# Expert down product with the slots as the stationary operand, in a two-layer mixture-of-experts and attention block

## The chip, the cores and the metric

One core of a Trainium2 chip runs the whole program. The metric is the device time of one execution in microseconds (us). The program has 128 "slots" of dense matrix work, and TensorE (PE), ScalarE (ACT), VectorE (DVE), GpSimd (POOL) and the DMA queues share it by semaphores.

## The reference, cut to what matters

The block is x + 0.5 FFN(LN x), then attention on LN x, then the FFN again with the same weights. x has 2048 tokens of 128 channels. Everything is float32. In the FFN every token goes through a shared expert (hidden width 1024), and the two best of 8 routed experts (hidden width 512) take it too, at most 320 tokens for each expert:

```
capacity = int(1.25 * T / E)                     # T = 2048, E = 8: 320
dispatch = argsort(~sel, axis=1)[:, :capacity]   # the first 320 tokens that chose expert e
xg = xf[dispatch]                                # [8, 320, 128]
gate = silu(einsum('ech,ehi->eci', xg, rg))      # rg, ru: [8, 128, 512]
up = einsum('ech,ehi->eci', xg, ru)
eout = einsum('eci,eih->ech', gate * up, rd)     # rd: [8, 512, 128]
contrib = eout * (w * valid)[..., None]
routed = zeros_like(xf).at[dispatch.reshape(-1)].add(contrib.reshape(-1, h))
shared = silu(x @ sg) * (x @ su) @ sd
return shared + routed
```

## The kernel before, in words

**Slots.** The dense work of one FFN layer is a list of units. A shared unit is one chunk of 512 tokens through the shared expert (8 slots; in layer 0 one of them is cut into two pieces of 4). An expert unit is one routed expert with its 320 token rows (4 slots). A slot is one tile of 128 hidden channels. There are 64 shared slots and 64 expert slots (16 expert units of 4) in the two layers. In slot n, `gate_up` (L419) makes the gate and the up product, three matmuls each (high and low parts of both operands, L438 to L440), in `psG` and `psU`. `silu` on ACT (L646) and `hidden` on DVE (L739) turn them into `Hd`, 128 hidden channels by 512 or 320 tokens. Two slots later `down` (L461) multiplies `Hd` with a tile of `wd` and sums over the unit's slots in `psD[u % 2]`.

**The two forms of `down`.** In a shared unit `Hd` is the stationary operand, in four blocks of 128 tokens, and `wd` moves (L476): the product has the tokens in its rows. In an expert unit `wd` is stationary and the 320 columns of `Hd` move, in a single matmul (L479): the product has the channels in its rows, and must be transposed before it can be scattered by token:

```
mm = pe.matmul(psD[u % 2][:, 0:N], wd[:, ht * P:(ht + 1) * P], Hd[:, n % H_RING, 0:N],
               start=(k == 0), stop=(k == tiles - 1))
```

Both operands are float32, and each float32 matmul of this kind stands in the trace as two weight loads and two matmul records. A transpose stands as one of each.

**From the product to memory, for each expert unit.** ACT copies `psD` to `oT` (`out_copy`, L675). PE transposes `oT` in three blocks of 128, 128 and 64 tokens into `psM[1]` (`out_turn`, L539). DVE multiplies the rows by the gate weights into `yw` (L877). POOL then issues three indirect DMAs that add the rows to the table `sums` in DRAM (`add_outputs`, L1036). When all experts of a layer have landed, SP reads `sums` back (L399), and DVE adds it to `X` (`add_sums`, L883 and L884).

**The order of the work.** It is written out by hand, in half slots. Tables (L22 to L83) place the routing, the attention and the splits of the weights; for the units a loop places the out steps: `out_copy` in the second half of slot last + 2, `out_turn` in the first half of slot last + 3. On PE a slot is `gate_up(n)`, then the first half's entries, then `down(n - 2)`, then the second half's. So the transposes stand between `gate_up(last + 3)` and `down(last + 1)`. Before an expert's first slot its rows are gathered (L382) and transposed the other way (`gathered`, L532), the last of its three blocks having 64 rows. `down_bank_read` (L443) makes PE wait until the unit two back has been read out of its bank of `psD`.

Of the kernel before, what the change touches and what calls it, by code (L numbers as in the profile page):

```python
# [13 lines left out]
P = 128  # L14
# [71 lines left out]
def macaron_block_kernel(nc, x, w_gate_up, w_down, w_attn, w_router, consts, out):  # L86
# [21 lines left out]
    CAP = max(int(1.25 * T / E), 1)  # L108
# [11 lines left out]
    BLOCKS = [(j * P, min(P, CAP - j * P)) for j in range((CAP + P - 1) // P)]  # L120
# [11 lines left out]
    RAW_RING, XG_RING, YW_RING, H_RING, XA_RING = 4, 6, 3, 3, 3  # L132


    SHARED, EXPERT = "shared", "expert"
# [6 lines left out]
    units, slots, first_slot, last_slot = [], [], {}, {}  # L142
    for l in range(LAYERS):
        for kind, i in order[l]:
            u = len(units)
            units.append((kind, l, i))
            base, tiles = i[1:] if kind == SHARED else (HT_SHARED + i * HT_EXPERT, HT_EXPERT)
# [11 lines left out]
    def at(engine, half_slot, name, arg):  # L159
        stages[engine].setdefault(half_slot, []).append((name, arg))  # L160

    for engine in (PE, ACTE, DVE):
        for u, (kind, l, i) in enumerate(units):
            if kind == SHARED:
                at(engine, 2 * (last_slot[u] + 2) + 1, "out_add", u)
            else:
                at(engine, 2 * (last_slot[u] + 2) + 1, "out_copy", u)
                at(engine, 2 * (last_slot[u] + 3), "out_turn", u)
                at(engine, 2 * first_slot[u] - (2 if (l, i) == (0, 0) else 3), "gathered", (l, i))
    for engine, table in ((PE, TENSOR_STAGES), (ACTE, SCALAR_STAGES), (DVE, VECTOR_STAGES)):  # L170
        for half_slot, name, arg in table:
# [3 lines left out]
    with ExitStack() as ctx:  # L175
        def sb(name, shape, dt=F32):
            return ctx.enter_context(nc.sbuf_tensor(name, shape, dt))

        def pb(name, shape):
            return ctx.enter_context(nc.psum_tensor(name, shape, F32))  # L180

        def sem(name):
            return ctx.enter_context(nc.semaphore(name))
# [6 lines left out]
        ident, block_mask = cst[:, 0:P], cst[:, P:2 * P]  # L190
# [10 lines left out]
        warm = sb("warm", [P, TPC])  # L201
# [6 lines left out]
        wd = sb("wd", [P, HT * P])  # L208
# [4 lines left out]
        xT_lo = sb("xT_lo", [P, T], F32R)  # L213
        S = sb("S", [P, 2, C])
        Hd = sb("Hd", [P, H_RING, C])
        oT = sb("oT", [P, CAP])
        xg = sb("xg", [P, XG_RING, NB, ROW])
        xgT_hi = sb("xgT_hi", [P, 2, CAP], F32R)
        xgT_lo = sb("xgT_lo", [P, 2, CAP], F32R)
# [3 lines left out]
        yw = sb("yw", [P, YW_RING, NB, H])  # L223
# [21 lines left out]
        place = sb("place", [P, TPC, E])  # L245
# [21 lines left out]
        psD = [pb(f"psD{i}", [P, C]) for i in range(2)]  # L267
        psM = [pb(f"psM{i}", [P, C]) for i in range(2)]
# [12 lines left out]
        msq_done, rms_pow = sem("msq_done"), sem("rms_pow")  # L281
        wr_hi_done, wr_done = sem("wr_hi_done"), sem("wr_done")
        gu_done, silu_done, hidden_done, down_done = sem("gu_done"), sem("silu_done"), sem("hidden_done"), sem("down_done")
        out_copied, out_turned = sem("out_copied"), sem("out_turned")
        out_read, logits_read, ranks_read = sem("out_read"), sem("logits_read"), sem("ranks_read")
        kq_read, attn_added = sem("kq_read"), sem("attn_added")
        dve_step, pool_step = sem("dve_step"), sem("pool_step")
# [20 lines left out]

        def tiles_of(c):
            return slice(c * TPC, (c + 1) * TPC)  # L310

        def experts_before(u):
            return sum(kind == EXPERT for kind, _, _ in units[:u])

        def gidx(l, e):
            return l * E + e

        def scatter_landed(eng, g):
            eng.wait_ge(scattered[g % YW_RING], 16 * NB * (g // YW_RING + 1))
# [89 lines left out]
        def _(pe):  # L409
            reader = [None, None]  # L410

            def take(bank, *read):

                if reader[bank]:
                    pe.wait_ge(*reader[bank])
                reader[bank] = read
                return psM[bank]

            def gate_up(n):  # L419
                u, k, tiles, ht, N = slots[n]  # L420
                kind, l, i = units[u]
                if n >= 2:
                    pe.wait_ge(hidden_done, n - 1)
                if l == 0 and (kind == EXPERT or i[0] == 0):
                    pe.wait_ge(lo_split, ht // HPP + 1)
                if k == 0:
                    if kind == SHARED:
                        pe.wait_ge(xT_lo_done, l * CHUNKS + i[0] + 1)
                    else:
                        pe.wait_ge(xg_lo_done, gidx(l, i) + 1)  # L430
                if kind == SHARED:
                    tokens = slice(i[0] * C, (i[0] + 1) * C)
                    hi, lo = xT_hi[:, tokens], xT_lo[:, tokens]
                else:
                    hi, lo = xgT_hi[:, gidx(l, i) % 2, :], xgT_lo[:, gidx(l, i) % 2, :]
                for half, ps in ((0, psG[n % 2]), (1, psU[n % 2])):
                    o = (2 * ht + half) * P
                    pe.matmul(ps[:, 0:N], wgu_hi[:, o:o + P], hi, start=True, stop=False)  # L438
                    pe.matmul(ps[:, 0:N], wgu_hi[:, o:o + P], lo, start=False, stop=False)  # L439
                    mm = pe.matmul(ps[:, 0:N], wgu_lo[:, o:o + P], hi, start=False, stop=True)  # L440
                mm.then_inc(gu_done, 1)

            def down_bank_read(u):  # L443
                if u >= 2:
                    if units[u - 2][0] == SHARED:
                        pe.wait_ge(out_read, u - 1)
                    else:
                        pe.wait_ge(out_copied, experts_before(u - 1))

            down_unit = [-1]  # L450

# [9 lines left out]
            def down(n):  # L461
                u, k, tiles, ht, N = slots[n]
                down_unit[0] = u
                pe.wait_ge(hidden_done, n + 1)
                if k == 0:
                    down_bank_read(u)
                if u == 0 and k == 0:
                    pe.wait_ge(down_in[0], 16)
                if units[u][0] == EXPERT and k == 0:
                    pe.wait_ge(down_in[1], 16)  # L470
                if units[u][0] == SHARED:


                    for t in range(TPC):
                        tokens = slice(t * P, (t + 1) * P)
                        mm = pe.matmul(psD[u % 2][:, tokens], Hd[:, n % H_RING, tokens], wd[:, ht * P:(ht + 1) * P],  # L476
                                       start=(k == 0 and t == 0), stop=(k == tiles - 1), skip_group_check=True)
                else:
                    mm = pe.matmul(psD[u % 2][:, 0:N], wd[:, ht * P:(ht + 1) * P], Hd[:, n % H_RING, 0:N],  # L479
                                   start=(k == 0), stop=(k == tiles - 1))  # L480
                mm.then_inc(down_done, 1)

            def transpose(q):
# [43 lines left out]
            def gathered(le):  # L527
# [3 lines left out]
                for j, (r0, n) in enumerate(BLOCKS):  # L531
                    mm = pe.transpose(ps[:, r0:r0 + n], xg[0:n, g % XG_RING, j, 0:H], ident[0:n, 0:n])  # L532
                mm.then_inc(xg_turned, 1)

            def out_turn(u):
                ps = take(1, out_read, u + 1)
                pe.wait_ge(out_copied, experts_before(u + 1))
                for j, (r0, n) in enumerate(BLOCKS):
                    mm = pe.transpose(ps[0:n, j * P:(j + 1) * P], oT[:, r0:r0 + n], ident)  # L539
                mm.then_inc(out_turned, 1)  # L540

            def a_turn(c):
                ps = take(0, xaT_done, c + 1)
# [49 lines left out]
            def a_out(c):  # L593
                ps = take(0, attn_added, c + 1)
                pe.wait_ge(mix_sb, c + 1)
                for t in range(TPC):
# [1 line left out]
                                   mix[:, t * BPC // TPC, :], start=True, stop=True)  # L598
                mm.then_inc(attn_ps, 1)

            do = dict(warm=warm, transpose=transpose, route=route, rank=rank, gathered=gathered, out_turn=out_turn,
                      a_turn=a_turn, a_gram=a_gram, a_gq=a_gq, a_kq=a_kq, a_pv=a_pv, a_mix=a_mix, a_out=a_out)

            for n in range(FIRST, LAST + 1):
# [10 lines left out]
        def _(act):  # L615
# [51 lines left out]
                act.wait_ge(xg_turned, g + 1)  # L667
                act.copy(xgT_hi[:, g % 2, :], psM[0][:, 0:CAP]).then_inc(xg_hi_done, 1)

            def out_copy(u):  # L670
                N = slots[last_slot[u]][4]
                act.wait_ge(down_done, last_slot[u] + 1)
                if experts_before(u):
                    act.wait_ge(out_turned, experts_before(u))
                act.copy(oT[:], psD[u % 2][:, 0:N]).then_inc(out_copied, 1)  # L675

            def a_turn(c):
                act.wait_ge(xa_turned, c + 1)
                if c >= XA_RING:
# [23 lines left out]
            def a_mix(c):  # L703
                small(c, mix_ps, 1, mix, mix_sb, attn_ps)

            do = dict(split=split, apply=apply, a_apply=a_apply, transpose=transpose, gate=gate, gathered=gathered, out_copy=out_copy,
                      a_turn=a_turn,
                      a_gram=a_gram, a_gq=a_gq, a_exp=a_exp, a_pv=a_pv, a_mix=a_mix)
            for n in range(FIRST, LAST + 1):
# [8 lines left out]
        def _(dve):  # L718
# [148 lines left out]
                    .then_inc(out_read, 1)  # L867
                dve.wait_ge(out_read, u + 1)

            def out_turn(u):  # L870

                g = gidx(*units[u][1:])
                dve.wait_ge(out_turned, experts_before(u + 1))
                if g >= YW_RING:
                    scatter_landed(dve, g - YW_RING)
                for j, (r0, n) in enumerate(BLOCKS):
                    ins = dve.tensor_scalar(yw[0:n, g % YW_RING, j, :], psM[1][0:n, j * P:(j + 1) * P],  # L877
                                            wsl[0:n, g % XG_RING, j:j + 1], None, ALU.mult)
                ins.then_inc(out_read, 1)

# [63 lines left out]
            def start(_):  # L944
# [8 lines left out]
                dve.tensor_tensor(wr_parts[:, 0, 1], wr[:], wr_parts[:, 0, 0].bitcast(F32), ALU.subtract).then_inc(wr_done, 1)  # L953

            do = dict(start=start, split=split, ln=ln, ln_var=ln_var, rms=rms, apply=apply, transpose=transpose, best=best, choose=choose,
                      rank=rank, place=place_rows, gathered=gathered, out_add=out_add, out_turn=out_turn, combine=combine, finish=finish,
                      a_stats=a_stats, a_var=a_var, a_kq=a_kq, a_own=a_own, a_exp=a_exp, a_norm=a_norm, a_out=a_out)
            dve.memset(ones[:], 1.0).then_inc(ones_set, 1)
            dve.memset(zeros[:], 0.0).then_inc(dve_const, 1)
# [128 lines left out]
```

## Time and profile before

| what | value |
|---|---|
| runs | 317.71 us (median of 3; 316.88 to 318.72) |
| the profiled execution, its own time | 316.35 us |
| its span, first to last instruction | 314.5 us |
| TensorE: matmul busy | 291.5 us, 93% of the span |
| TensorE: weight loads busy | 252.0 us |
| VectorE, ScalarE, GpSimd busy | 194.8, 125.1, 136.2 us |
| mean granted TensorE clock | 0.992 |

The profile is one execution. The records of matmuls overlap, since the engine is pipelined and their ends are modelled: what a matmul costs is the distance to the next start, and the chain of waits gives that distance. The profiled execution itself took 1.36 us less than the median of the runs. Idle time of an engine that is not on the chain costs nothing.

### The profile page before, as it was taken

The page shows a single profiled execution, that of the slowest core. Times are in us where ns is not written, and L with a number is a line of the kernel's source. Part 1 is how long each engine was busy: PE and PEld are TensorE (multiplying, and loading weights), DVE is VectorE, ACT ScalarE, POOL GpSimd, SP SyncE. Part 2 cuts the span into 40 slices and gives each one's busy share as a digit, 9 for nine tenths or more (in the row PEclk, how much of TensorE's full clock was granted, in tenths as well). Part 3 has the DMA queues.
Part 4 walks back from the last instruction along what each step waited for, and adds up shares of the span by engine and source line. Part 5 has one row for each costly group of instructions (what it writes and reads, how often), then busy time and mean ns, then how long its engine had stood idle before and what let it go on. Part 6 is the DMA issues. An engine that isn't in the chain of part 4 may idle for free.

```text
span 314.5 us, 5410 instructions
## 1 busy us (share of the span) xinstructions
PE 291.5 (93%) x1788; PEld 252.0 (80%) x1788; DVE 194.8 (62%) x710; ACT 125.1 (40%) x282; POOL 136.2 (43%) x156
## 2 busy tenths in 40 slices
PE   0699999999999999997989999999999999999990
PEld 0579878888888888977777999888898888888880
DVE  4998465456766673387769688754344566553464
ACT  2583432334553443226643544342233434334220
POOL 5677777600344433323023377777600334443300
PEclk9999999999999999999999999999999999999996
DMA  7957953222459600162000011110050020101067
GB/s 205 294 150 255 365 169 107 67 65 87 124 138 280 225 25 21 39 185 67 2 1 2 9 46 42 44 36 3 3 131 0 23 63 22 31 29 28 21 179 221
DMA packets 32987, 29.91 MB, mean 95 GB/s; under 512 B 3841, under 2 KB 26552, under 8 KB 32832
## 3 DMA queue, kind: packets, MB, share of 16 engines
q1 hardware_dynamic: 29088, 24.03, 26.2%
q0 software_dynamic: 3584, 5.34, 5.6%
q8 instruction: 14, 0.23, 0.3%
q10 hardware_dynamic: 288, 0.20, 0.3%
q14 instruction: 13, 0.11, 0.1%
HBM read 16.27 MB, written 14.89 MB: 99 GB/s over the span
## 4 chain that ended last, share of the span: by engine, by line
PE 67%; POOL 9%; issue 9%; DVE 8%; DMA 4%; ACT 1%; SPq 1%; POOLq 0%; DVEq 0%
PE psD L479 11%; PE psD L476 10%; POOL rows L1024 8%; PE psG L438 7%; PE psG L440 6%; PE psU L438 6%; PE psG L439 6%; PE psU L440 6%; PE psU L439 6%; PE psM L532 2%; PE psM L539 2%; DVE stat L750 2%; DMA X<-x 1%; PE psM L597 1%; PE psM L557 1%
## 5 line engine op out<-in xcount | busy, mean ns | idle before, releaser
L646 ACT ACTIVATE S<-psG 128x512 f32<-128x512 f32 (+1 forms) x128 | 66.2, 517 | 132.8 <-PE psU L440 132.6
L739 DVE TENSOR_TENSOR Hd<-S,psU 128x512 f32<-128x512 f32 (+1 forms) x128 | 74.6, 584 | 68.5 <-ACT S L646 62.0
L1036 POOL DMA_INDIRECT sums<-yw,home x48 | 45.4, 946 | 94.4 <-DVE yw L877 84.6
L1024 POOL DMA_INDIRECT rows<-XN,place_u x64 | 63.6, 994 | 22.7 <-issue 17.8
L476 PEld LDWEIGHTS psD<-wd,Hd 128*128 128x128 f32 x512 | 65.2, 191 | 3.4
L476 PE MATMUL psD<-wd,Hd 128*128 128x128 f32 x512 | 67.7, 276 | 0.0
L479 PE MATMUL psD<-Hd,wd 128*128 128x320 f32 x128 | 44.8, 432 | 0.0
L438 PE MATMUL psG<-xT_hi,wgu_hi 128*128 128x512 f32 x64 | 32.3, 505 | 1.0 <-DVE Hd L739 0.4
L438 PE MATMUL psG<-xgT_hi,wgu_hi 128*128 128x320 f32 x64 | 31.9, 499 | 0.0
L995 POOL TENSOR_TENSOR rstd<-var_eps,mhalf 128x4 f32<-128x4 f32 x11 | 12.6, 1149 | 38.2 <-DVE var_eps L760 38.1
L440 PE MATMUL psG<-xT_hi,wgu_lo 128*128 128x512 f32 x64 | 25.7, 402 | 0.0
L438 PE MATMUL psU<-xT_hi,wgu_hi 128*128 128x512 f32 x64 | 25.7, 402 | 0.0
L439 PE MATMUL psG<-xT_lo,wgu_hi 128*128 128x512 f32 x64 | 25.6, 400 | 0.0
L440 PE MATMUL psU<-xT_hi,wgu_lo 128*128 128x512 f32 x64 | 25.4, 397 | 0.0
L439 PE MATMUL psU<-xT_lo,wgu_hi 128*128 128x512 f32 x64 | 25.3, 396 | 0.0
L877 DVE TENSOR_SCALAR yw<-psM,wsl 128x128 f32<-128x128 f32 (+1 forms) x48 | 13.8, 342 | 12.8 <-PE psM L539 12.8
L479 PEld LDWEIGHTS psD<-Hd,wd 128*128 128x128 f32 x128 | 21.1, 188 | 0.3
L440 PE MATMUL psU<-xgT_hi,wgu_lo 128*128 128x320 f32 x64 | 19.8, 309 | 0.0
L439 PE MATMUL psU<-xgT_lo,wgu_hi 128*128 128x320 f32 x64 | 19.8, 309 | 0.0
L440 PE MATMUL psG<-xgT_hi,wgu_lo 128*128 128x320 f32 x64 | 19.8, 309 | 0.0
L438 PE MATMUL psU<-xgT_hi,wgu_hi 128*128 128x320 f32 x64 | 19.7, 309 | 0.0
L439 PE MATMUL psG<-xgT_lo,wgu_hi 128*128 128x320 f32 x64 | 19.7, 308 | 0.0
(129 smaller groups left out, 472.2 us busy)
## 6 DMA issues: line engine op xcount, KB each, us to landing
raw<-w_gate_up SPq DMA_DIRECT2D x20, 256.0 KB, 2.8
sums<-zeros SPq DMA_DIRECT2D x16, 256.0 KB, 4.1
sums<-sums SPq DMA_DIRECT2D x16, 256.0 KB, 3.4
rows<-init_row SPq DMA_DIRECT2D x2, 1320.0 KB, 9.7
xg<-rows SPq DMA_DIRECT2D x16, 132.0 KB, 2.4
wd<-w_down SPq DMA_DIRECT2D x1, 2048.0 KB, 10.0
rows<-XN,place_u POOLq DMA_INDIRECT x64, 2.3
out<-X SPq DMA_DIRECT2D x4, 256.0 KB, 3.2
```

Of the source, the lines that this page charges most:

```text
L438: pe.matmul(ps[:, 0:N], wgu_hi[:, o:o + P], hi, start=True, stop=False)
L439: pe.matmul(ps[:, 0:N], wgu_hi[:, o:o + P], lo, start=False, stop=False)
L440: mm = pe.matmul(ps[:, 0:N], wgu_lo[:, o:o + P], hi, start=False, stop=True)
L476: mm = pe.matmul(psD[u % 2][:, tokens], Hd[:, n % H_RING, tokens], wd[:, ht * P:(ht + 1) * P], start=(k == 0 and t == 0), stop=(k == tiles ...
L479: mm = pe.matmul(psD[u % 2][:, 0:N], wd[:, ht * P:(ht + 1) * P], Hd[:, n % H_RING, 0:N], start=(k == 0), stop=(k == tiles - 1))
L532: mm = pe.transpose(ps[:, r0:r0 + n], xg[0:n, g % XG_RING, j, 0:H], ident[0:n, 0:n])
L646: act.activation(S[:, n % 2, 0:N], psG[n % 2][:, 0:N], ACT.Silu).then_inc(silu_done, 1)
L739: dve.tensor_tensor(Hd[:, n % H_RING, 0:N], S[:, n % 2, 0:N], psU[n % 2][:, 0:N], ALU.mult)\
L877: ins = dve.tensor_scalar(yw[0:n, g % YW_RING, j, :], psM[1][0:n, j * P:(j + 1) * P], wsl[0:n, g % XG_RING, j:j + 1], None, ALU.mult)
L995: then(pool.tensor_tensor(rstd[:, k, ts], var_eps[:, k, ts], mhalf[:], ALU.pow))
L1024: pool.indirect_dma_start(out=rows_dram[l], out_offset=bass.IndirectOffsetOnAxis(ap=place_u[:, l, k, c * TPC + t:c * TPC + t + 1], axis=0) ...
L1036: pool.indirect_dma_start(out=sums_dram[l], out_offset=bass.IndirectOffsetOnAxis(ap=home[0:n, g % XG_RING, j:j + 1], axis=0), in_=yw[0:n, ...
```

## The change

In an expert unit `down` now takes `Hd` as the stationary operand in three blocks (128, 128 and 64 tokens), and `wd` moves, as in a shared unit. The product has the tokens in its rows. `out_copy` (ACT), `out_turn` (PE) and the tile `oT` go. The weighing step stays on DVE under the name `out_weigh`, reads `psD` and waits for `down_done`; its place in the table is half a slot earlier. The wait of PE for a bank of `psD` is on `out_read` for every kind of unit.

```diff
             else:
-                at(engine, 2 * (last_slot[u] + 2) + 1, "out_copy", u)
-                at(engine, 2 * (last_slot[u] + 3), "out_turn", u)
+                at(engine, 2 * (last_slot[u] + 2) + 1, "out_weigh", u)
...
             def down_bank_read(u):
                 if u >= 2:
-                    if units[u - 2][0] == SHARED:
-                        pe.wait_ge(out_read, u - 1)
-                    else:
-                        pe.wait_ge(out_copied, experts_before(u - 1))
+                    pe.wait_ge(out_read, u - 1)
...
                 else:
-                    mm = pe.matmul(psD[u % 2][:, 0:N], wd[:, ht * P:(ht + 1) * P], Hd[:, n % H_RING, 0:N],
-                                   start=(k == 0), stop=(k == tiles - 1))
+                    for j, (r0, rows) in enumerate(BLOCKS):
+                        mm = pe.matmul(psD[u % 2][0:rows, j * P:(j + 1) * P], Hd[:, n % H_RING, r0:r0 + rows],
+                                       wd[:, ht * P:(ht + 1) * P], start=(k == 0 and j == 0), stop=(k == tiles - 1),
+                                       skip_group_check=True)
...
-            def out_turn(u):
-                ps = take(1, out_read, u + 1)
-                pe.wait_ge(out_copied, experts_before(u + 1))
-                for j, (r0, n) in enumerate(BLOCKS):
-                    mm = pe.transpose(ps[0:n, j * P:(j + 1) * P], oT[:, r0:r0 + n], ident)
-                mm.then_inc(out_turned, 1)
...
-            def out_copy(u):
-                N = slots[last_slot[u]][4]
-                act.wait_ge(down_done, last_slot[u] + 1)
-                if experts_before(u):
-                    act.wait_ge(out_turned, experts_before(u))
-                act.copy(oT[:], psD[u % 2][:, 0:N]).then_inc(out_copied, 1)
...
-            def out_turn(u):
+            def out_weigh(u):
 
                 g = gidx(*units[u][1:])
-                dve.wait_ge(out_turned, experts_before(u + 1))
+                dve.wait_ge(down_done, last_slot[u] + 1)
                 if g >= YW_RING:
                     scatter_landed(dve, g - YW_RING)
                 for j, (r0, n) in enumerate(BLOCKS):
-                    ins = dve.tensor_scalar(yw[0:n, g % YW_RING, j, :], psM[1][0:n, j * P:(j + 1) * P],
+                    ins = dve.tensor_scalar(yw[0:n, g % YW_RING, j, :], psD[u % 2][0:n, j * P:(j + 1) * P],
                                             wsl[0:n, g % XG_RING, j:j + 1], None, ALU.mult)
                 ins.then_inc(out_read, 1)
```

TensorE at the slot that follows an expert unit, before: the six gate and up products, the three transposes, then `down` of the next unit's slot.

```order
L438 MATMUL psG<-xgT_hi,wgu_hi 128x320 [waits lo_split,hidden_done]
L439 MATMUL psG<-xgT_lo,wgu_hi 128x320
L440 MATMUL psG<-xgT_hi,wgu_lo 128x320
L438 MATMUL psU<-xgT_hi,wgu_hi 128x320
L439 MATMUL psU<-xgT_lo,wgu_hi 128x320
L440 MATMUL psU<-xgT_hi,wgu_lo 128x320
L539 MATMUL psM<-cst,oT 128x128 [waits out_copied,ranks_read]
L539 MATMUL psM<-cst,oT 128x128
L539 MATMUL psM<-cst,oT 64x128
L479 MATMUL psD<-Hd,wd 128x320 [waits down_in1,out_read,hidden_done]
```

The same place of TensorE with the change (the lines are those of the changed file; L471 is the expert form of `down`):

```order
L432 MATMUL psG<-xgT_hi,wgu_hi 128x320 [waits lo_split,hidden_done]
L433 MATMUL psG<-xgT_lo,wgu_hi 128x320
L434 MATMUL psG<-xgT_hi,wgu_lo 128x320
L432 MATMUL psU<-xgT_hi,wgu_hi 128x320
L433 MATMUL psU<-xgT_lo,wgu_hi 128x320
L434 MATMUL psU<-xgT_hi,wgu_lo 128x320
L471 MATMUL psD<-wd,Hd 128x128 [waits down_in1,out_read,hidden_done]
L471 MATMUL psD<-wd,Hd 128x128
L471 MATMUL psD<-wd,Hd 64x128
```

The transposes are gone, and each of the `down` products is three matmuls with 128 moving columns in place of one with 320.

VectorE after the last slot of the first expert unit, before:

```order
L739 TENSOR_TENSOR Hd<-S,psU 128x320 [waits down_done,silu_done]
L745 TENSOR_TENSOR wgu_lo<-raw,wgu_hi 128x512 [waits hi_split] x2
L739 TENSOR_TENSOR Hd<-S,psU 128x320 [waits down_done,silu_done]
L877 TENSOR_SCALAR yw<-psM,wsl 128x128 [waits out_turned]
L877 TENSOR_SCALAR yw<-psM,wsl 128x128
L877 TENSOR_SCALAR yw<-psM,wsl 64x128
L739 TENSOR_TENSOR Hd<-S,psU 128x320 [waits down_done,silu_done]
```

and with the change:

```order
L718 TENSOR_TENSOR Hd<-S,psU 128x320 [waits down_done,silu_done]
L724 TENSOR_TENSOR wgu_lo<-raw,wgu_hi 128x512 [waits hi_split] x2
L718 TENSOR_TENSOR Hd<-S,psU 128x320 [waits down_done,silu_done]
L856 TENSOR_SCALAR yw<-psD,wsl 128x128 [waits down_done]
L856 TENSOR_SCALAR yw<-psD,wsl 128x128
L856 TENSOR_SCALAR yw<-psD,wsl 64x128
L718 TENSOR_TENSOR Hd<-S,psU 128x320 [waits down_done,silu_done]
```

The order on VectorE is the same; the first `yw` reads `psD`, and waits for `down_done` in place of `out_turned`.

## Rows read from the trace of the kernel before

**Rows 1.** The page's head and its busy time of each engine.

```profile
span 314.5 us, 5410 instructions
...
PE 291.5 (93%) x1788; PEld 252.0 (80%) x1788; DVE 194.8 (62%) x710; ACT 125.1 (40%) x282; POOL 136.2 (43%) x156
```

**Rows 2.** The chain that ended last, by line: shares of the span.

```profile
PE psD L479 11%; PE psD L476 10%; POOL rows L1024 8%; PE psG L438 7%; PE psG L440 6%; PE psU L438 6%; PE psG L439 6%; PE psU L440 6%; PE psU L439 6%; PE psM L532 2%; PE psM L539 2%; DVE stat L750 2%; DMA X<-x 1%; PE psM L597 1%; PE psM L557 1%
```

**Rows 3.** The chain, 102.9 to 107 us: start, us on the chain, what.

```profile
103.34 0.54 PE psD L479 x2
103.88 0.15 PE psG L438
...
104.61 0.15 PE psU L440
104.76 0.33 PE psM L539 x3
105.09 0.54 PE psD L479 x2
105.63 0.42 PE psM L532 x3
106.05 0.35 PE psG L438
106.40 0.15 PE psG L439
```

**Rows 4.** The chain, 68 to 71 us: expert gate_up beside shared down.

```profile
68.31 0.89 PE psD L476 x8
69.20 0.15 PE psG L438
...
70.08 0.89 PE psD L476 x8
```

**Rows 5.** Busy time in an expert unit: stretch, length, then each engine, PEclk, DMA.

```profile
258.24:264.87 6.63, 6.63 (x39) 5.70 (x39) 3.83 (x12) 2.60 (x7) 2.83 (x3) 1.00 0.20 50
```

**Rows 6.** The transposes by form (used rows*columns of the array): busy us, mean ns.

```profile
L539 PE MATMUL psM<-cst,oT 128*128 128x128 f32 x32 | 6.1, 271 | 0.0
...
L539 PE MATMUL psM<-cst,oT 128*64 128x128 f32 x16 | 4.4, 272 | 0.0
```

**Rows 7.** In order of time, 102.4 to 106.3 us: start, us, engine, what [idle before].

```profile
102.43 0.49 DVE L739 TENSOR_TENSOR Hd<-S,psU 128x320 f32<-128x320 f32 x1 [0.20 <-ACT S L646]
...
103.85 0.49 DVE L739 TENSOR_TENSOR Hd<-S,psU 128x320 f32<-128x320 f32 x1 [0.93 <-ACT S L646]
...
103.92 0.43 ACT L675 COPY oT<-psD 128x320 f32<-128x320 f32 x1
...
104.80 0.44 ACT L646 ACTIVATE S<-psG 128x320 f32<-128x320 f32 x1 [0.46 <-PE psU L440]
...
105.13 0.86 DVE L877 TENSOR_SCALAR yw<-psM,wsl 128x128 f32<-128x128 f32 x3 [0.79 <-PE psM L539]
...
105.91 0.47 DVE L739 TENSOR_TENSOR Hd<-S,psU 128x320 f32<-128x320 f32 x1
...
106.26 0.96 POOL L1036 DMA_INDIRECT sums<-yw,home  x1 [3.19 <-DVE yw L877]
```

**Rows 8.** VectorE in order of time, where layer 0's sums come in.

```profile
135.87 0.69 DVE L739 TENSOR_TENSOR Hd<-S,psU 128x512 f32<-128x512 f32 x1 [1.05 <-issue]
136.47 0.69 DVE L883 TENSOR_TENSOR X<-X,sums 128x512 f32<-128x512 f32 x1
```

**Rows 9.** The chain at the end of the program.

```profile
303.73 0.61 ACT S L646
304.41 0.69 DVE Hd L739
305.10 0.61 DVE X L883
...
306.86 3.40 DMA sums<-sums
```

More of the change, by code:

```diff
@@ L215, in macaron_block_kernel @@
         Hd = sb("Hd", [P, H_RING, C])
-        oT = sb("oT", [P, CAP])
         xg = sb("xg", [P, XG_RING, NB, ROW])
@@ L283, in macaron_block_kernel @@
         gu_done, silu_done, hidden_done, down_done = sem("gu_done"), sem("silu_done"), sem("hidden_done"), sem("down_done")
-        out_copied, out_turned = sem("out_copied"), sem("out_turned")
         out_read, logits_read, ranks_read = sem("out_read"), sem("logits_read"), sem("ranks_read")
@@ L310, in tiles_of @@
             return slice(c * TPC, (c + 1) * TPC)
-        def experts_before(u):
-            return sum(kind == EXPERT for kind, _, _ in units[:u])
         def gidx(l, e):
@@ L599, in a_out @@
                 mm.then_inc(attn_ps, 1)
-            do = dict(warm=warm, transpose=transpose, route=route, rank=rank, gathered=gathered, out_turn=out_turn,
+            do = dict(warm=warm, transpose=transpose, route=route, rank=rank, gathered=gathered,
                       a_turn=a_turn, a_gram=a_gram, a_gq=a_gq, a_kq=a_kq, a_pv=a_pv, a_mix=a_mix, a_out=a_out)
@@ L704, in a_mix @@
                 small(c, mix_ps, 1, mix, mix_sb, attn_ps)
-            do = dict(split=split, apply=apply, a_apply=a_apply, transpose=transpose, gate=gate, gathered=gathered, out_copy=out_copy,
+            do = dict(split=split, apply=apply, a_apply=a_apply, transpose=transpose, gate=gate, gathered=gathered,
                       a_turn=a_turn,
@@ L955, in _ @@
             do = dict(start=start, split=split, ln=ln, ln_var=ln_var, rms=rms, apply=apply, transpose=transpose, best=best, choose=choose,
-                      rank=rank, place=place_rows, gathered=gathered, out_add=out_add, out_turn=out_turn, combine=combine, finish=finish,
+                      rank=rank, place=place_rows, gathered=gathered, out_add=out_add, out_weigh=out_weigh, combine=combine, finish=finish,
                       a_stats=a_stats, a_var=a_var, a_kq=a_kq, a_own=a_own, a_exp=a_exp, a_norm=a_norm, a_out=a_out)
```

## The prediction

> **What bounds the kernel now.** I read the page's head first [rows 1]: TensorE's matmuls are busy for 93% of the span, VectorE for 62%, ScalarE for 40%. A busy share is an average, so the next view is the chain of waits. Its shares by line [rows 2] are led by the expert `down` product with 11% of 314.5 us, 34.6 us; that is 64 slots by 0.54 us, so every one of them lies on the chain. The transposes L539 have 2%, and their 16 groups of 0.33 us are 5.3 us; the chain's list in order of time shows all 16. ScalarE's copy to `oT` is not among the lines.
>
> Then the chain in order of time, for one expert unit [rows 3]. From one L438 to the next, a plain slot is six gate and up matmuls of about 0.147 us (0.88) and 0.54 for L479: 1.42 us. The slot with L539 has 0.33 more. The slot with L532 pays 0.42 and then 0.35 where an L438 elsewhere costs 0.15. A unit is 4 x 1.42 + 0.33 + 0.62 = 6.63 us, and the stretch of a whole unit [rows 5] has this length, TensorE busy in all of it at a granted clock of 1.00 (its higher level, 2.4 GHz). **In the expert units TensorE is the bound, without gaps**, and what is put on it or taken from it there moves the end one for one.
>
> **The change, part by part.**
>
> 1. *`down` in three blocks: +8.2 us.* The new form does exist in the trace: the shared `down` L476, float32, 128 stationary tokens, `wd` moving with 128 columns. Four blocks stand there as 8 records, 0.89 us on the chain, 0.111 us a record. The best sample are the slots where expert gate_up stands beside a shared `down` [rows 4]: 0.89 again, so the neighbours' form does not matter. Three blocks are 6 records: 6 x 0.111 = 0.67 us in place of 0.54. Per slot +0.13 (0.1275 unrounded), times 64 slots: +8.2 us. The old form moved 320 columns for two loads; the new moves 384, since the last block of 64 tokens still moves all 128 columns of `wd`; by columns alone 0.54 would become 0.65, and the rest is what the shorter records cost each.
>
> 2. *The last block.* Here is the one thing that L476 doesn't show: only 64 of the array's columns are used. Its nearest row is the last transpose of L539, form 128*64 [rows 6]. The three transposes together cost 0.33 us, 0.11 each, the 128*64 one and the return to 128*128 included [rows 3], and one record of it is as long as of the others (272 and 271 ns). So I give the last block the full 0.111 a record. The lower bound is half price, by the columns used: 0.11 less a slot, -7.1 us in all. The upper bound is the form 64*128 of L532, which does cost something: 0.42 + 0.35 against 0.33 + 0.15, 0.29 us for going into the form and back. On 64 slots that is +18.6 us. L539's row is nearest, since it uses the same rows and columns of the array as the new block; L532 cuts the rows.
>
>    The Trainium skill (TensorEngine Tiling (Array Packing), Key Properties) says that changing the tiling mode drains TensorE, and lists 128x64 as a mode of its own. By that rule each expert slot would pay two changes, and the sum would be the upper bound's. The trace agrees for L532 (0.29 us extra) and doesn't for L539 (nothing extra at 0.33 for three); I follow the row and keep the rule as a rival.
>
> 3. *The transposes go: -5.3 us.* 16 groups of 0.33 us, all on the chain.
>
> 4. *ScalarE's copy goes: 0.* 16 x 0.43 us [rows 7], beside TensorE's work. The `S` activation after it started 0.46 us after an idle ScalarE, so it delayed nothing.
>
> 5. *The weighing moves to `psD`: 0 on the chain.* VectorE keeps the order of its queue. Before, `yw` started at 105.13, after 0.79 us of waiting for L539, and the `Hd` behind it at 105.91 where its `S` was ready at 105.24 [rows 7]. Now `yw` waits for the unit's last `down`, which follows directly on the gate_up whose `S` and `Hd` VectorE works on at the same time (0.44 + 0.49 us behind the product, against 0.67). So it should start right after that `Hd`, some 0.8 us earlier in its slot, and the next `Hd` too. Nobody on TensorE waited for either: `Hd` is needed two slots later. The wait of TensorE for a bank of `psD` is on this step now; it is due a whole unit later, 5 to 6 us. That is the cover; were it gone, each unit would pay for the 0.86 us of `yw`.
>
> 6. *The scatter starts earlier: 0.* POOL waited 3.19 us for each unit's `yw` [rows 7], so it has room. Where layer 0's sums come in, the first add stands right behind an `Hd` with no wait for DMA [rows 8]: what comes before it is TensorE's chain. At the end the add of the second chunk stands behind the last `Hd` too, and then the read of 3.40 us that this add releases [rows 9]. This tail is counted from TensorE's last product, so it moves as a whole.
>
> 7. *Issue, registers, other queues: 0.* The waits on two semaphores go; SP and POOL issue the same DMAs in the same order.
>
> Sum: 8.2 - 5.3 = **+2.9 us**. On the profiled execution's own 316.35 us that is 319.3; that execution was 1.36 us below the median of the runs, 317.71, and on the median the sum gives **320.6 us**, 0.9% slower. 0.5%, 1.6 us, is about what a measurement of this kernel can tell from no change.
>
> **The rivals.**
>
> - *The form 128*64 drains the array.* For it: L532's 0.29 us for a form with half the rows, and the rule above. Against: 0.33 us for L539's three, with the change into the form and out of it. All 64 expert slots would be 0.29 longer: 320.6 + 18.6 = 339.2 us. Chance 6%.
> - *The last block costs by its columns (not slower).* One mechanism: in each expert slot the two records with 64 stationary columns take half the distance, 0.055 in place of 0.111. For it: half the weights are to be loaded. Against: the same block among the transposes is no cheaper than its fellows, and 128 columns move through whatever the number of stationary ones. It decides from 0.045 us saved a slot, where the sum is zero; in full it saves 0.11 x 64 = 7.1 and gives 320.6 - 7.1 = 313.5 us, 1.3% faster. Chance 3%.
> - *The sum's two terms nearly cancel, no change to be measured.* Two small terms of opposite sign: were the records 0.105 us apart in place of 0.111, the first would be 5.8 us and the time 318.2. The transposes' 0.11 and L476's 0.111 speak against it, but the runs shown spread over 1.8 us, more than half the sum. Chance 13%, at about 318.5.
> - *The path behind `down` turns into the bound* (`out_weigh` or ScalarE late, TensorE waiting). Idle times of 0.93 us on VectorE in every plain slot and 2.60 us busy of 6.63 on ScalarE [rows 5, 7] speak against it, and a longer slot makes them larger. At most the unit's 0.86 us of `yw` would come up, 16 times, 13.8 us: 334.4. Chance 2%.
>
> **How the numbers follow.** The forecast has 76%. Slower by over 0.5%: forecast, drain and late path, with a little of the third case, 0.84; within 0.5%: 0.13; faster: 0.03, the half-price block. The range of the forecast is +2.9 with about 0.7 for the rounding of the per-record times (0.002 us on 384 records is 0.8), and 1 us on each side for the medians. It reaches down to 318.6 to take in most of the third case, and up to 323.2 for a slot that is 0.02 to 0.03 us longer than summed (a change of form that costs a tenth of L532's). The two dear rivals and the half-price one, 11%, stay outside.
>
> **What would show it.** In the changed kernel's chain: `down` of the experts at 0.67 us x6 where L479 had 0.54 x2, and no transposes of `oT`. A plain expert slot of 1.55 us, a unit of 6.81 in place of 6.63, TensorE busy in all of it at a clock of 1.00. `yw` with little or no idle time before it, ScalarE 7 us less busy, the tail after the last product as long as before (10.8 us). A plain slot near 1.84 would mean that the form drains; one near 1.44, that the last block is cheap; a wait of TensorE for `yw`, that step 5 is wrong.

## The result, and the profile after

The changed kernel takes 340.47 us (median of 4 runs, 340.12 to 341.55) against 317.29 us for the kernel before on the same chip: ratio 1.073, 95% interval 1.068 to 1.078. That is 23.2 us slower. The forecast was 2.9 us slower, in a range that ended at 323.2 us; the measured time lies outside it, close to where the first rival, the draining form, put it (339.2).

The page's head and busy times of the changed kernel, and its chain by line:

```profile
span 338.3 us, 5779 instructions
...
PE 314.8 (93%) x1996; PEld 268.3 (79%) x1996; DVE 193.7 (57%) x710; ACT 118.4 (35%) x266; POOL 135.9 (40%) x156
...
PE psD L471 15%; PE psD L467 10%; PE psG L432 9%; POOL rows L1003 8%; PE psG L434 5%; PE psG L433 5%; PE psU L432 5%; PE psU L434 5%; PE psU L433 5%; PE psM L525 3%; DMA X<-x 2%; DVE stat L729 1%; PE psM L583 1%; PE psM L543 1%; DMA sums<-sums 1%
```

The span grew by 23.8 us, and the share by line says where: `down` of the experts (L471 now, L479 in [rows 2]) went from 11% to 15%, and L432, the first gate matmul of a slot (L438 before), from 7% to 9%. L525 (L532 before) has 3% where it had 2%. TensorE is busy for 93% of the span in both kernels; this share hides the whole loss.

The chain in order of time, for the same kind of place as [rows 3]: a plain expert slot, then one in which the next expert's rows are transposed (start, us on the chain, what).

```profile
109.78 0.34 PE psG L432
110.12 0.15 PE psG L433
110.27 0.14 PE psG L434
...
110.71 0.15 PE psU L434
110.86 0.81 PE psD L471 x6
111.66 0.35 PE psG L432
...
112.74 0.81 PE psD L471 x6
113.55 0.57 PE psM L525 x3
114.12 0.34 PE psG L432
```

Two things are to be seen. Six records of `down` hold 0.81 us, not the 0.67 of the sum. And the L432 behind them holds 0.35, which in the expert units before only the one behind L532 did; the others had 0.15 [rows 3]. The slot is 1.88 us long (110.86 to 112.74). Where `down` is followed by L525 in place of L432, L525 pays: 0.57 for its three in place of 0.42. Per expert unit that is 4 x 0.14 + 3 x 0.20 + 0.15 = 1.31 us, 21.0 us for 16 units. With the sum's +2.9 it makes 23.9, and the span grew by 23.8.

A whole unit, from one L525 to the next (stretch, length, each engine, granted clock, DMA), answers to [rows 5]:

```profile
81.10:89.22 8.12, 8.12 (x52) 6.72 (x53) 4.89 (x15) 3.20 (x7) 2.83 (x4) 1.00 0.26 69
```

8.12 us in place of 6.63, with TensorE shown busy in all of it and the clock at 1.00, the higher level. The idle time is not in the matmuls' row, since the modelled ends cover it. It can be seen on the weight loads. `down` by form (used rows*columns, shape, count, busy us, mean ns, idle us before):

```profile
L471 PE MATMUL psD<-wd,Hd 128*128 128x128 f32 x256 | 38.8, 274 | 0.0
L471 PE MATMUL psD<-wd,Hd 128*64 128x128 f32 x128 | 27.7, 298 | 0.0
```

```profile
L471 PEld LDWEIGHTS psD<-wd,Hd 128*128 128x128 f32 x256 | 35.9, 190 | 0.3
L471 PEld LDWEIGHTS psD<-wd,Hd 128*64 128x64 f32 x128 | 12.2, 134 | 7.7
```

The loads of the form 128*64 have 7.7 us of idle time before them, those of 128*128 have 0.3. By the starts in the trace, a load of `down` in the full form starts 0.002 us after the start of the matmul ahead of it (median of 256); the first load into the form 128*64 starts 0.203 us after it, in all 64 slots. The matmul records of this form are longer too, 298 ns on average against 274. The next load, that of L432, waits as well, and starts 0.201 us after the last matmul of `down` (weight loads in order of time):

```profile
76.22 0.87 PEld L471 LDWEIGHTS psD<-wd,Hd 128*128 128x128 f32 x6
77.26 0.19 PEld L432 LDWEIGHTS psG<-xgT_hi,wgu_hi 128*128 128x128 f32 x1 [0.17 <-issue]
```

The kernel before had the same mark in one place: the load into L532's form 64*128 started 0.201 us after the matmul ahead, and the load behind it 0.199. The load into L539's form 128*64 started after 0.002 us, and so did the one behind it.

The rest of the kernel did what it was expected to. `yw` starts with no idle time before it, where it waited for 0.79 us in [rows 7]:

```profile
111.77 0.85 DVE L856 TENSOR_SCALAR yw<-psD,wsl 128x128 f32<-128x128 f32 x3
```

and the end of the program, from the last product, has the length of [rows 9]: 338.3 - 327.5 = 10.8 us.

```profile
327.29 0.25 PE psU L434
327.54 0.02 issue
327.56 0.61 ACT S L632
```

### The profile page after: what moved, and what is told of

Read it like the earlier page. It is cut to its first block, busy times and chain, and to the rows that moved or that the text cites. A ratio compares the mean times of both kernels' runs of the same rounds, so it can differ in the third digit from the quotient of the medians.

```text
span 338.3 us, 5779 instructions
## 1 busy us (share of the span) xinstructions
PE 314.8 (93%) x1996; PEld 268.3 (79%) x1996; DVE 193.7 (57%) x710; ACT 118.4 (35%) x266; POOL 135.9 (40%) x156
## 4 chain that ended last, share of the span: by engine, by line
PE 70%; POOL 8%; issue 8%; DVE 8%; DMA 4%; ACT 1%; SPq 1%; POOLq 0%; DVEq 0%
PE psD L471 15%; PE psD L467 10%; PE psG L432 9%; POOL rows L1003 8%; PE psG L434 5%; PE psG L433 5%; PE psU L432 5%; PE psU L434 5%; PE psU L433 5%; PE psM L525 3%; DMA X<-x 2%; DVE stat L729 1%; PE psM L583 1%; PE psM L543 1%; DMA sums<-sums 1%
## 5 line engine op out<-in xcount | busy, mean ns | idle before, releaser
L471 PE MATMUL psD<-wd,Hd 128*128 128x128 f32 (+1 forms) x384 | 62.0, 282 | 0.0
L471 PEld LDWEIGHTS psD<-wd,Hd 128*128 128x128 f32 (+1 forms) x384 | 48.1, 171 | 8.0
L432 PE MATMUL psG<-xT_hi,wgu_hi 128*128 128x512 f32 x64 | 31.6, 493 | 1.0 <-DVE Hd L718 0.4
L432 PE MATMUL psG<-xgT_hi,wgu_hi 128*128 128x320 f32 x64 | 26.4, 413 | 0.0
L432 PE MATMUL psU<-xT_hi,wgu_hi 128*128 128x512 f32 x64 | 25.6, 400 | 0.0
L432 PE MATMUL psU<-xgT_hi,wgu_hi 128*128 128x320 f32 x64 | 19.7, 308 | 0.0
L610 ACT ACTIVATE XN<-X,shift,rstd 128x128 f32<-128x128 f32 x44 | 18.1, 484 | 2.5 <-POOL shift L975 2.4
## 6 DMA issues: line engine op xcount, KB each, us to landing
sums<-zeros SPq DMA_DIRECT2D x16, 256.0 KB, 10.8
```

Source lines behind the costliest of these rows:

```text
L471: mm = pe.matmul(psD[u % 2][0:rows, j * P:(j + 1) * P], Hd[:, n % H_RING, r0:r0 + rows], wd[:, ht * P:(ht + 1) * P], start=(k == 0 and j = ...
L610: ins = act.activation(XN[:, t, 0:H], X[:, t, :], ACT.Identity, bias=shift[:, k, t:t + 1], scale=rstd[:, k, t:t + 1])
```

## The experiments

Theory D, formed from the trace above: the form 128*64 costs about 0.34 us a slot (0.14 for entering it, 0.20 for leaving it), in its own place, and the rest of the sum was right. Each experiment was timed against the kernel before on the same chip, whose median lay between 316.50 and 317.15 us.

**e1_pad: the form alone is taken away.** The changed kernel, but the third block takes 128 columns of `Hd`.

```diff
-                        mm = pe.matmul(psD[u % 2][0:rows, j * P:(j + 1) * P], Hd[:, n % H_RING, r0:r0 + rows],
+                        mm = pe.matmul(psD[u % 2][:, j * P:(j + 1) * P], Hd[:, n % H_RING, r0:r0 + P],
```

> The changed kernel with the last block padded: all 128 columns of the array are used in the third down matmul of an expert slot (the stationary operand takes columns 256 to 383 of Hd; the rows from the last 64 are computed and not read). Theory D (the form 128*64 costs 0.34 us a slot, for going into it and back): all of it goes, an expert slot is 1.55 us, and the time is that of the prediction's sum, 317.3 + 2.9 = 320.2 us. Rival M (three matmuls with Hd stationary are dearer than in the shared units, whatever the form): it stays at 340 us.

Measured: 319.75 us, ratio 1.0079 (1.005 to 1.0108), +2.6 us. Twice the stationary columns in that block, and 20.7 us faster than the changed kernel. The chain of e1_pad:

```profile
88.56 0.67 PE psD L471 x6
89.23 0.15 PE psG L432
...
90.11 0.67 PE psD L471 x6
```

0.67 for six records and 0.15 for the L432 behind: both as the sum had them, and a slot of 1.55 us. Rival M falls.

**e2_no_turn: the removed part alone.** The kernel before without `out_copy` and `out_turn`; `yw` is made from `psD` as it stands, so the output is wrong and only the time is of use.

```diff
-                at(engine, 2 * (last_slot[u] + 2) + 1, "out_copy", u)
-                at(engine, 2 * (last_slot[u] + 3), "out_turn", u)
+                at(engine, 2 * (last_slot[u] + 2) + 1, "out_weigh", u)
...
-                dve.wait_ge(out_turned, experts_before(u + 1))
+                dve.wait_ge(down_done, last_slot[u] + 1)
```

> The kernel before without the copy to oT and the transposes; VectorE weighs psD as it stands, so the output is of channels for tokens: it leaves out the transposition. It prices the removed part alone. If the 16 transposes lie on the chain at 0.33 us each: 317.3 - 5.3 = 312.0 us. If something else ends as late (VectorE, the scatter), or the wait on psD costs: 314 to 318 us.

Measured: 311.95 us, ratio 0.9824 (0.977 to 0.9878), -5.2 us. The transposes lie on the chain in full. Since e1_pad differs from this kernel by the three-block `down` alone, that term is 319.75 - 311.95 = 7.8 us; the sum had 8.2.

**e3_plain_turn and e8_plain_turn_pad: the form in another place.** Why did the 128*64 record among the transposes cost nothing [rows 6]? In e3_plain_turn the three are ordinary float32 matmuls, in a bank of their own, with no accumulation; e8_plain_turn_pad pads the third to 128 columns.

```diff
-                    mm = pe.transpose(ps[0:n, j * P:(j + 1) * P], oT[:, r0:r0 + n], ident)
+                    mm = pe.matmul(ps[0:n, j * P:(j + 1) * P], oT[:, r0:r0 + n], ident, start=True, stop=True)
```

> The kernel before with its three transposes of oT made as ordinary float32 matmuls against the identity, so two loads and two matmuls each, in the forms 128*128, 128*128, 128*64. Theory D with the form draining for any matmul that is not a transpose: 16 x (0.33 + 0.34) = +10.8, 328.1 us, and the records of the third are spaced as in the changed down (0.20 into it). If the form costs only when it accumulates in psD, or not at all outside down: 16 x 0.33 = +5.3, 322.6 us.

> e3_plain_turn with its third matmul padded to 128 columns. Theory D: e3_plain_turn has 16 x 0.33 for the second loads and matmuls and 16 x 0.34 for the form, and the second goes: 327.4 - 5.4 = 322.0 us. If a plain matmul against the identity is dearer than 0.111 a record for another reason: above 324 us.

Measured: e3_plain_turn 327.4 us, ratio 1.0311 (1.0253 to 1.0369), +10.3 us; e8_plain_turn_pad 322.5 us, ratio 1.0193 (1.0158 to 1.0229), +5.9 us. The chain of e3_plain_turn:

```profile
93.18 0.81 PE psM L539 x6
93.98 0.74 PE psD L479 x2
```

The same 0.81 for six records as in the changed `down`, and the L479 behind pays 0.20 (0.74, before 0.54). The chain of e8_plain_turn_pad, padded:

```profile
92.38 0.67 PE psM L539 x6
93.05 0.54 PE psD L479 x2
```

So the cost belongs to the form in an ordinary float32 matmul. It needs neither `Hd`, nor `psD`, nor accumulation, nor the gate matmuls behind it. The form is worth 0.34 x 16 = 5.4 us by the chain, and 10.3 - 5.9 = 4.4 by the medians, whose intervals leave room for both.

**e4_defer: as many narrow matmuls, a quarter of the changes.** The changed kernel; the 64-token blocks of a unit's four slots are issued together in its last slot, with a ring of six `Hd`.

```diff
-                    for j, (r0, rows) in enumerate(BLOCKS):
+                    for j, (r0, rows) in enumerate(BLOCKS[:-1]):
...
+                    if k == tiles - 1:
+                        j, (r0, rows) = NB - 1, BLOCKS[-1]
+                        for kk in range(tiles):
+                            mm = pe.matmul(psD[u % 2][0:rows, j * P:(j + 1) * P],
+                                           Hd[:, (n - k + kk) % H_RING, r0:r0 + rows],
+                                           wd[:, (ht - k + kk) * P:(ht - k + kk + 1) * P], start=False,
+                                           stop=(kk == tiles - 1), skip_group_check=True)
```

> The changed kernel with the 64-token blocks of a unit's four slots held back and issued together at the unit's last slot (ring of six Hd): as many matmuls of 64 columns, a quarter of the changes of form. If a change of form is what costs: 317.3 + 2.9 + 16 x 0.34 = 325.6 us. If each matmul with 64 stationary columns costs more: it stays near 340 us. In between if the second record of each pair (0.160 in place of 0.111) pays too: about 328 us.

Measured: 324.82 us, ratio 1.0219 (1.0164 to 1.0275), +7.7 us. Over e1_pad, which has no such form, it is 5.1 us for 16 changes and back, 0.32 each; the changed kernel is 20.7 us over e1_pad for 64, 0.32 each. The chain of e4_defer:

```profile
92.15 1.02 PE psD L477 x8
93.17 0.35 PE psG L432
```

Eight records of 64 columns in a row take 1.02 us, that is 8 x 0.11 and 0.14 once. Once in the form, a narrow matmul costs as much as a wide one; the change of form is what is paid.

**e7_96: where the form begins.** The changed kernel with 96 columns in the third block (`r0:r0 + cols`, `cols = max(rows, 96)`).

> The changed kernel with 96 stationary columns in the third block in place of 64 (columns 256 to 351 of Hd, 32 rows are not read). If the form is one of 64 columns at most, 96 use the whole array: 319.7 us as with 128. If every number under 128 is a form of its own: about 340 us.

Measured: 319.07 us, ratio 1.0089 (1.006 to 1.0119). 96 columns are as good as 128; no run tried a number between 64 and 96.

**e5_gather_pad and e6_both_pad: the same cost, already in the kernel before.** The last block of the gathered rows has 64 rows, and L532 and the L438 behind it paid 0.29 us for it in each unit [rows 3].

```diff
-                    mm = pe.transpose(ps[:, r0:r0 + n], xg[0:n, g % XG_RING, j, 0:H], ident[0:n, 0:n])
+                    mm = pe.transpose(ps[:, r0:r0 + P], xg[:, g % XG_RING, j, 0:H], ident)
```

> The kernel before, with the last block of the gathered rows (L532, 64 rows) transposed with all 128 rows of the array (rows 64 to 127 of that block of xg are zero from the start). Theory D, a form costs 0.29 us for going in and back there too: 16 x 0.29 = -4.6, 312.6 us. If what follows L532 is held by something else (the rows' arrival, the splits), it stays at 317 us.

> e1_pad with the same padding of the gathered rows: no 64-wide form is left in the expert units. Theory D: 319.75 - 4.6 = 315.1 us. If the two paddings share something: nearer to 319.75.

Measured: e5_gather_pad 312.26 us, ratio 0.9873 (0.9842 to 0.9904), 4.3 us faster than the kernel before; e6_both_pad, on top of e1_pad, 315.34 us, ratio 0.9944 (0.9917 to 0.997), 4.4 us faster than e1_pad. The chain of e5_gather_pad:

```profile
91.44 0.33 PE psM L532 x3
91.76 0.15 PE psG L438
```

The fastest version is therefore the kernel before with this padding: it keeps the wide `down` with its transposes. e5_gather_pad and e6_both_pad differ as the two kernels do, in `down`, the transposes and the copy, now without any change of form that costs (the 128*64 among e5_gather_pad's transposes is the free one), and the new one is 3.1 us behind: the sum's +2.9.

**e9_f32r_turn: transposing, or a single pass?** The kernel before with the transposes as single-pass float32r matmuls, with `oT` rounded to float32r.

```diff
-        oT = sb("oT", [P, CAP])
+        oT = sb("oT", [P, CAP], F32R)
+        ident_r = sb("ident_r", [P, P], F32R)
...
+                dve.tensor_copy(ident_r[:], ident)
...
-                    mm = pe.transpose(ps[0:n, j * P:(j + 1) * P], oT[:, r0:r0 + n], ident)
+                    mm = pe.matmul(ps[0:n, j * P:(j + 1) * P], oT[:, r0:r0 + n], ident_r[:], start=True, stop=True)
```

> The kernel before with the transposes of oT as single-pass matmuls (float32r: one load and one matmul record each, like a transpose) against a float32r identity; oT is rounded to float32r, so the last bits of the experts' outputs are other ones. It asks why the transposes' 128*64 record paid nothing: because they are transposes, or because they are one pass. If the transposes alone are exempt: the third record is entered at about 0.20 instead of 0.11 and left with a delay too, 0.2 to 0.3 us a unit, 16 units: 320 to 322 us against 317. If a single pass is exempt: the distances stay at 0.11 and the time at 317 us.

Measured: 315.94 us, ratio 0.9977 (0.994 to 1.0014), no difference. The chain:

```profile
79.31 0.23 PE psM L540 x3
79.54 0.59 PE psD L480 x2
```

Three single-pass records in 0.23 us, and 0.05 more in the L480 behind: nothing near 0.34. The third record does start 0.115 us after the second, where the second starts 0.058 after the first. That need not be the form: a load that follows one of 128 columns starts 0.108 us after it here, and the loads of the third record and of L480's second each follow such a one. No run pads these matmuls, so up to 0.10 us a unit is not told apart. What is missing is the long wait: the load into the form starts 0.054 us after the matmul ahead of it (0.203 in e3_plain_turn), and the load out of it 0.003 (0.201). That last load, in e9_f32r_turn and then in e3_plain_turn:

```profile
79.32 0.30 PEld L480 LDWEIGHTS psD<-Hd,wd 128*128 128x128 f32 x2
```

```profile
93.91 0.30 PEld L479 LDWEIGHTS psD<-Hd,wd 128*128 128x128 f32 x2 [0.17 <-issue]
```

These float32r matmuls are ordinary ones, so a matmul need not be a transpose to escape the wait. A single record with one load escaped it in both cases, and float32 in two records did not. What decides is open, the number of records, the type, or for the float32 transposes that they are transposes: no kernel here has a two-record matmul of another type, or a one-record one of float32 that doesn't transpose.

## Why the prediction was wrong, point by point

- **What bounds the kernel**: right for the expert units. TensorE had no gap there, and what was added to its chain (21.0 + 2.9 us) is what the span grew by (23.8).
- **Step 1, `down` in three blocks, +8.2**: right in size, 7.8 by e1_pad against e2_no_turn, 0.67 for six records in e1_pad.
- **Step 2, the last block: this is the step that failed.** It took 0 for going into the form 128*64 and back, after L539's row, "nearest, since it uses the same rows and columns of the array". The changed kernel pays 21.0 us by the chain and 20.7 against e1_pad. The nearness was taken in the wrong respect: L539 is one record and one load, `down` is float32 in two. e3_plain_turn shows that the same block in the same place pays once it is an ordinary float32 matmul, and L532, the far row, had the right behaviour and nearly the price: 0.29 against 0.34. With the upper bound in place of 0 the forecast would have been 339.2, as the first rival said. Its 18.6 us fell short of 21.0, since going in and back costs 0.33 us a slot for this form (21.0 over 64 slots) and 0.29 for L532's; the rival had the mechanism, and a price borrowed from the other form.
- The rule of the Trainium skill (TensorEngine Tiling (Array Packing), Key Properties) is that a change of tiling mode drains TensorE; its modes, 128x64 and 64x128 among them, stand there under Available Configurations. As a rival it was weighed at 6%, and for `down` it came true. The traces agree for `down` (0.33 us a slot), for e3_plain_turn (0.34) and for L532 (0.29); they don't for the one-record matmuls with 64 columns, L539 and e9_f32r_turn. That the wait is one for the array to empty is the rule's word; the traces show the late loads and the price. The trace before held the effect once and its absence once, which is no ground for 76% against 6%.
- **Step 3, the transposes, -5.3**: -5.2 in e2_no_turn.
- **Steps 4 to 7, nothing on the chain**: right. ScalarE is 6.7 us less busy (7 forecast), `yw` waits for nothing and TensorE not for it, the tail is 10.8 us as before, and e1_pad ends within 0.5 us of the sum.
- The range (318.6 to 323.2) left the drain outside, by its chance of 6%. The rivals "half price" and "late path" have nothing for them in any trace. The near cancelling of the sum's two terms, at 13%, is not borne out either: the records of e1_pad stand 0.111 us apart, and the new `down` is 3.1 us behind once every costly form is padded away.

## What to carry to other kernels

Look at the remainder block before a product is cut into blocks: with ordinary float32 matmuls a block of 64 stationary columns cost 0.32 us each time the array went into that form and back, more than the whole 128-column block in its place (0.22), and padding it to 128 or 96 columns was free; one matmul that holds 0.35 us where its fellows hold 0.15 is the mark of it, and was worth 4.3 us in the kernel as it stood. When two rows disagree on the price of an operation that the trace doesn't have, compare first how the matmul is issued (records and loads to one matmul, type) and only then its shape, and give the dearer row a chance that fits.

## What the runs showed of the hardware that was not expected

- The cost of the column form depends on how the matmul is issued: 0.34 us for float32 in two records, none among one-record transposes (0.33 for three), and no wait of the load behind one-record float32r matmuls (0.003 us after the matmul ahead, against 0.201). The row form 64*128 costs 0.29 us even for one-record transposes.
- It does not show as idle time of the matmuls, only in the distance of starts and before the weight loads: 7.7 us in all before the form 128*64. Where a change of form costs, the load that makes it starts 0.20 us after the matmul ahead of it, for the column form and the row form alike; the other loads of `down` in the full form start after 0.002.
- A float32 matmul with 64 or 96 stationary columns is hardly faster than one with 128: 1.02 us for eight records of 64 (0.14 of it the change), 0.66 for e7_96's six, 0.67 for e1_pad's.
